# The start of a fused attention and feed-forward kernel rebuilt: maxima in two steps, narrow bias rows, a double-buffered layer norm, and new instruction orders

**Trace summary.** How to read it: one execution, slowest core, us unless ns; L and a number is a source line. 1 busy time by engine, 2 the same in 40 slices (tenths; PEclk the granted TensorE clock), 3 DMA queues, 4 the chain that set the end, 5 groups by cost and what they waited for, 6 DMA issues and landing times.

```text
span 2075.1 us, 59804 instructions
## 1 busy us (share of the span) xinstructions
PE 1883.9 (91%) x24328; PEld 1356.7 (65%) x24328; DVE 1245.8 (60%) x2138; ACT 1099.4 (53%) x1725; POOL 939.1 (45%) x961
## 2 busy tenths in 40 slices
PE   1368678999999999999999999999999999999998
PEld 0245444476777677777767676767777777767786
DVE  5766546565666756675566656666667566554322
ACT  2436778655555555564555555555555555554222
POOL 2524534444445544554454445554465445434422
PEclk9679889999999999999999999999999999999999
DMA  6654522156456654465565645664466454553543
GB/s 176 231 143 112 138 59 50 47 149 143 124 139 147 162 117 133 125 161 125 129 158 136 147 123 144 153 148 123 132 150 158 117 150 114 132 144 118 176 146 133
DMA packets 352481, 280.75 MB, mean 135 GB/s; under 512 B 284896, under 2 KB 286048, under 8 KB 351200
## 3 DMA queue, kind: packets, MB, share of 16 engines
q1 hardware_dynamic: 335712, 265.34, 49.0%
q10 hardware_dynamic: 16512, 11.64, 2.3%
HBM read 188.84 MB, written 20.97 MB: 101 GB/s over the span
## 4 chain that ended last, share of the span: by engine, by line
PE 67%; DMA 7%; POOL 7%; DVE 6%; issue 6%; SPq 4%; ACT 2%; POOLq 0%; DVEq 0%; ACTq 0%
PE ps L783 24%; PE ps L806 11%; PE ps L726 5%; PE ps L714 4%; PE ps L738 4%; PE ps L772 4%; PE ps L631 4%; PE ps L754 4%; DMA qT<-tok 3%; SPq L564 3%; PE ps L681 2%; DMA xT<-nhl 2%; PE ps L759 2%; DVE mx L1226 1%; PE ps L619 1%
## 5 line engine op out<-in xcount | busy, mean ns | idle before, releaser
L1346 POOL TENSOR_TENSOR pr<-p,pr 128x512 f16<-128x512 f32 x256 | 296.2, 1157 | 335.4 <-ACT p L950 335.4
L1226 DVE TENSOR_REDUCE mx<-ps 128x2 f32<-128x1024 f32 x256 | 310.8, 1222 | 202.7 <-PE ps L726 201.9
L783 PEld LDWEIGHTS ps<-x2T,gate_w 128*128 128x128 f16 x6144 | 363.0, 98 | 49.6 <-issue 3.5
L783 PE MATMUL ps<-x2T,gate_w 128*128 128x128 f16 x6144 | 386.3, 220 | 0.8 <-DVE gate_w L1174 0.4
L783 PE MATMUL ps<-x2T,up_w 128*128 128x128 f16 x6144 | 386.1, 220 | 0.0
L806 PE MATMUL ps<-room 128*128 128x512 f16 x1536 | 372.6, 380 | 5.4 <-DMA room<-down_mid 3.5
L944 ACT ACTIVATE pr<-ps,exp_scale 128x1024 f16<-128x1024 f32 x256 | 284.7, 1112 | 169.1 <-PE ps L738 165.9
L783 PEld LDWEIGHTS ps<-x2T,up_w 128*128 128x128 f16 x6144 | 352.6, 98 | 29.9 <-issue 21.5
L1374 POOL TENSOR_TENSOR room<-room 128x256 f16<-128x256 f32 x256 | 172.5, 674 | 309.7 <-ACT room L980 309.4
L1240 DVE TENSOR_TENSOR pr<-ps,pr 128x512 f16<-128x512 f32 x256 | 175.3, 685 | 153.5 <-ACT ps L955 153.4
L806 PEld LDWEIGHTS ps<-room 128*128 128x128 f16 x1536 | 141.5, 98 | 154.4 <-issue 9.1
(11 more groups left out here) (176 smaller groups left out, 2404.9 us busy)
## 6 DMA issues: line engine op xcount, KB each, us to landing
room<-down_mid SPq DMA_DIRECT2D x256, 512.0 KB, 3.4
xa<-in_x SPq DMA_DIRECT2D x32, 256.0 KB, 3.5
xr<-in_x SPq DMA_DIRECT2D x32, 256.0 KB, 3.4
y_mid<-xr SPq DMA_DIRECT2D x32, 256.0 KB, 2.4
room<-y_mid ACTq DMA_DIRECT2D x32, 256.0 KB, 2.9
out<-room SPq DMA_DIRECT2D x24, 256.0 KB, 2.5
x2T<-in_W_gate SPq DMA_DIRECT2D x5, 1024.0 KB, 5.9
gate_w<-in_W_down SPq DMA_DIRECT2D x4, 1024.0 KB, 8.7
```

The lines of the kernel that those rows point to most:

```text
L783: mm = nc.tensor.matmul(ffn_ps[i % 2][:, col:col + P], weights[:, j // 4, kt, pw, j % 4 * P:(j % 4 + 1) * P], x2T[:, px, kt, t * P:(t + 1) ...
L1226: nc.vector.tensor_reduce(mx[:, 2 * tp:2 * tp + 2, h], work[k], AX.X, ALU.max).then_inc(sm_freed.sem, 1)
L1346: nc.gpsimd.tensor_tensor(lo, p32[:], hi, ALU.subtract).then_inc(p_low.sem, 1)
```

**Old kernel.**

| | before |
|---|---|
| median of the timed runs | 2077.78 us |
| profiled execution, its own time | 2076.92 us |
| its span | 2075.1 us |
| TensorE busy | 1883.9 us (91%) |
| VectorE busy | 1245.8 us (60%) |
| ScalarE busy | 1099.4 us (53%) |
| GpSimd busy | 939.1 us (45%) |
| granted TensorE clock, mean | 0.97 |
| TensorE's share of the chain that ended last | 67% |

**Task.**

```python
x = x + ln(attn(ln(x)))
x = x + ln(ffn(ln(x)))

def attn(x):
    c_kv = x @ W_dkv + b_dkv                  # 512 -> 128
    v = c_kv @ W_uv + b_uv                    # 128 -> 512
    c_q = x @ W_dq + b_dq
    q = rotary(c_q @ W_qr + b_qr)
    k = rotary(x @ W_kr + b_kr)
    return softmax(q @ k.T / sqrt(32)) @ v @ W_o + b_o   # per head

def ffn(x):
    x = fwht(x * SU_ug) / 64
    up, gate = x @ W_up.T * (Ws_up * 64), x @ W_gate.T * (Ws_gate * 64)
    x = fwht(silu(gate) * up * SU_dp) / 64
    return x @ W_down.T * (Wscale_dp * 64)
```

**Patch.** The maxima of all attention weights but W_o are reduced over partitions first (aall) and scaled (asc); W_o follows in steps of its own (oall, asd). The bias rows are made on one partition: the high part on ScalarE (arh, brh), the low part by one VectorE instruction a row (row_low). In the first batch the layer norm has two buffers for its split tile, and ln1_in is two semaphores. The semaphores are primed by GpSimd and not by the DMA queue's engine (SP), which issues two weight loads ahead of that; the small vectors are loaded by SP (ldv) and not by ScalarE's queue. Raw chunks and gate weights have new places. Waits that hold only for the first batch leave the loop. All orders and the assignment of PSUM slots (UPPER) are new.

```diff
 FRONT = dict(
     PE="""
-        bos c.1 c.0 proj.0 v.0 v.1 proj.1 smax.0.0 dy.0 smax.0.1 smax.0.2 dy.1 smax.0.3 smax.0.4 dy.2 smax.0.5
...
+        bos c.1 c.0 proj.0 v.0 v.1 proj.1 smax.0.0 smax.0.1 smax.0.2 smax.0.3 smax.0.4 smax.0.5 smax.0.6 smax.0.7 dy.0
+        dy.1 st.0 dy.2 dy.3 st.1 av.0 dy.4 dz.0 smax.1.0 dy.5 st.2 dz.1 smax.1.1 dy.6 smax.1.2 av.1 av.2 st.3 dz.2
...
     ACT="""
-        xn.0 xn.1 xn.2 ash.0 ash.1 ash.2 ash.3 ash.4 ash.5 ash.6 ash.7 ash.8 ash.9 ash.10 ash.11 xn.3 c.1 cut.0 c.0
-        cut.1 v.0 cut.2 tk.0.0 tk.0.1 v.1 cut.3 dyh.0 tk.1.0 dyh.1 dyh.2 dyh.3 dyh.4 tk.1.1 exp.0 exq.0 exr.0 dyh.5
...
+        xn.0 xn.1 xn.2 xn.3 ash.0 ash.1 arh ash.2 ash.3 c.1 ash.4 ash.5 ash.6 ash.7 c.0 ash.8 ash.9 brh ash.10 ash.11
+        v.0 tk.0.0 tk.0.1 v.1 cut.0 cut.1 cut.2 cut.3 dyh.0 tk.1.0 dyh.1 exp.0 dyh.2 tk.1.1 exq.0 exr.0 dyh.3 exp.1
...
     DVE="""
-        init amx.0 amx.1 abias amx.2 hads xs.0 xs.1 amx.3 xn.0 xn.1 amx.4 xs.2 xn.2 amx.5 xs.3 mx.0 asc arow brow xn.3
-        mx.1 mx.2 mx.3 dmx mx.4 dsc c.1 mx.5 c.0 mx.6 proj.0 v.0 mx.7 v.1 mx.8 proj.1 smax.0.0 smax.0.1 dyl.0 smax.0.2
...
+        init xs.0 xs.1 amx.0 xn.0 xn.1 amx.2 amx.1 amx.4 abias xs.2 amx.3 mx.0 xs.3 xn.2 xn.3 asc amx.5 hads mx.1 mx.2
+        c.1 arow asd c.0 mx.3 dmx brow proj.0 v.0 dsc mx.4 mx.5 v.1 proj.1 smax.0.0 smax.0.1 smax.0.2 smax.0.3
...
     POOL="""
-        xs.0 xs.1 xn.0 xn.1 xs.2 aall xn.2 xs.3 asl.0 asl.1 asl.2 asl.3 asl.4 asl.5 asl.6 asl.7 asl.8 asl.9 asl.10
-        asl.11 xn.3 dall cut.0 cut.1 proj.0 cut.2 tok.0.0 tok.0.1 cut.3 proj.1 tok.1.0 fall tok.1.1 low.0 low.1 cut.4
...
+        xs.0 xs.1 xn.0 xn.1 xs.2 aall xs.3 xn.2 xn.3 asl.0 asl.1 oall asl.2 asl.3 asl.4 asl.5 asl.6 asl.7 asl.8 asl.9
+        dall proj.0 tok.0.0 tok.0.1 asl.10 asl.11 cut.0 cut.1 cut.2 cut.3 proj.1 tok.1.0 xs.0@1 tok.1.1 low.0 low.1
...
     SP="""
-        xl.0 xl.1 lda.0 lda.1 lda.2 lda.3 lda.4 xl.2 ln1.0 lda.5 ln1.1 xl.3 ldx.0 ldx.1 ln1.2 ldx.2 ldx.3 ldx.4 raw.0
...
+        lda.1 lda.0 ldx.0 xl.0 xl.1 ldv.2 lda.2 ldv.1 lda.4 ldx.1 ldv.0 lda.3 xl.2 lda.5 xl.3 ln1.0 ln1.1 ldv.3 ldv.4
+        ldx.2 ln1.2 ln1.3 ldx.3 ldx.4 raw.0 raw.1 ldx.5 stk.0.0 stk.0.1 raw.2 raw.3 ldx.6 ldx.7 xl.0@1 stq.0 stk.1.0
...
 ORDER = dict(
     PE="""
-        st.8 av.7 st.9 gate.4@-1 up.4@-1 down.2@-1 av.8 st.10 gate.5@-1 up.5@-1 down.3@-1 smax.2.0 av.9 gate.6@-1
+        av.7 st.8 gate.4@-1 st.9 up.4@-1 down.2@-1 gate.5@-1 st.10 av.8 up.5@-1 smax.2.0 down.3@-1 gate.6@-1 smax.2.1
...
-        for c in counts:
-            sp.sem_inc(c.sem, c.per)
-        sp.sem_inc(primed, 1)
...
+        ahead = next(i for i, (b, s) in enumerate(FRONT["SP"]) if s[0] != "lda" and not (s[0] == "xl" and s[1] < 2))
+        for b, s in FRONT["SP"][:ahead]:
+            parts[s[0]](b, *s[1:])
+        sp.wait_ge(primed, 1)
+        run(sp, "SP", parts, ahead)
...
     def raw_(b, k):
-        if k == 0:
-            sp.wait_ge(a_lo, A_N)
+        if k < 3:
+            sp.wait_ge(a_lo, 4 * k + 4)
...
-                turn(xT, 0, t, ln1_in)
+                turn(xT, t % 2 if first(b) else 0, t, ln1_in[t % 2])
...
     def proj(b, g):
-        pe.wait_ge(a_lo, 8)
-        pe.wait_ge(a_rows, 1)
-        pe.wait_ge(*ln1_in.at(b, 16 * T - 1))
+        if first(b):
+            pe.wait_ge(a_lo, 8)
+            pe.wait_ge(a_rows, 1)
...
+    def arh(b):
+        sc.wait_ge(a_second, 1)
+        for rows, i, factor in (((32, 96), 0, scale[:, C_KR:C_KR + 1]), ((0, 64), 1, tmp[:, 3:4])):
+            for r in rows:
+                ins = nc.scalar.activation(bias_qk[r:r + 1, :], b512[r:r + 1, i, :], ACT.Copy, scale=factor[r:r + 1, :])
+        ins.then_inc(r_hi, 1)
...
     def xn(b, t):
         sc.wait_ge(*x_n.at(b, t))
-        sc.wait_ge(*ln1_in.at(b, 16 * t - 1))
-        nc.scalar.activation(nhl[:, 0, 0, :], xa[:, t % 2, :], ACT.Copy).then_inc(x_hi.sem, 1)
+        prior = t - 2 if first(b) else t - 1
+        sc.wait_ge(*ln1_in[prior % 2].at(b, 16 * (prior // 2) + 15))
+        nc.scalar.activation(nhl[:, t % 2 if first(b) else 0, 0, :], xa[:, t % 2, :], ACT.Copy).then_inc(x_hi.sem, 1)
...
-    def bias_rows(dst, src, rows, factor1, factor2):
-        link(ts(src, src, factor1, factor2, ALU.mult, ALU.mult))
-        link(nc.vector.tensor_copy(parts[:, 0:256].bitcast(F16), src))
-        link(tt(parts[:, 256:512].bitcast(F16), src, parts[:, 0:256].bitcast(F16), ALU.subtract))
-        for r, half in zip(rows, range(2)):
-            ins = nc.vector.tensor_copy(dst[r:r + 1, :], parts[r:r + 1, 256 * half:256 * half + 256].bitcast(F16))
-        return ins
+    def row_low(dst, src, r, factor):
+        return stt(out=dst[r:r + 1, :], in0=src[r:r + 1, :], scalar=factor[r:r + 1, :], in1=dst[r:r + 1, :],
+                   op0=ALU.mult, op1=ALU.subtract)
...
     def aall(b):
-        pool.wait_ge(a_max, 1)
-        nc.gpsimd.partition_all_reduce(m_all, m_own, P, RMAX).then_inc(a_all, 1)
+        pool.wait_ge(a_max, 5)
+        pool.wait_ge(a_bias, 1)
+        nc.gpsimd.partition_all_reduce(m_all[:, 0:C_O], m_own[:, 0:C_O], P, RMAX).then_inc(a_all, 1)
+
+    def oall(b):
+        pool.wait_ge(o_max, 1)
+        nc.gpsimd.partition_all_reduce(m_all[:, C_O:C_ALL], m_own[:, C_O:C_ALL], P, RMAX).then_inc(o_all, 1)
```

**Predicted.** TensorE nearly fills the loop (584.22 of 600 us), so the change acts in the front, where TensorE stands idle. Terms: -30 - 10 + 10 - 8 - 4 = -42 us, giving 2036 us, range 2010 to 2060.

**Outcome.** Run time went down by 1.1%.

The kernel after took 2057.06 us (median of 4 runs, 2054.54 to 2058.91) against 2077.99 us (2077.76 to 2081.83): 20.9 us less, a ratio of 0.9889 with a 95% interval of 0.9868 to 0.9910. The profiled execution took 2057.66 us, its span 2055.8 us. The forecast was 2036 us, 2010 to 2060.

The account below looks back on a forecast made before the run.

Parts of the forecast that it names:

- The first projection starts near 48 us, 30 us earlier: Front: first projection starts once the first scaled weights and four transposes are there, about 48 us, not 78.58; -30 us.
- Another 10 us for the first score maxima: Front: token tiles no longer stand behind ScalarE's and GpSimd's weight splits before the first score maxima; some 10 us more.
- Three quarters of that reach the end: Front: of 40 us gained, the weight conversion, which moves less than attention, gives perhaps a quarter back; +10 us.
- The new order of the start wins some 8 us: Front, 240 to 320 us: no engine was full, so the new order may win some idle time; -8 us.
- The loop gives 4 us, or loses 8 us a batch by late queries: Loop: waits of 6 to 7 us per batch may change by 2 us either way; -4 us counted for all.
- that rival: Loop: new order makes transposed queries and scores late, 8 us more in seven batches; 2092 us; slower given 0.06.

**Why the prediction's range held, and its middle did not.**

**What made the kernel faster.** The main cause is the new order of steps in the weight conversion. In that part of the start ScalarE and TensorE now work at the conversion and at attention together: from 240 to 320 us ScalarE was busy 58.6 of the 80 us before and 79.1 after, TensorE 55.8 and 75.7. From the first split of W_down on GpSimd to the first output projection it took 277.1 us before and 244.1 us after. In ten kernels that stretch was 239.5 to 244.1 us with the new orders and 275.9 to 279.1 us with the old, whatever stood ahead of it. With the new orders alone, and every mechanism of the kernel before, the kernel took 2039.3 us against 2078.4 us; the stretch was 243.8 us there, and the loop, from the first to the last output projection, took 1546.2 us against 1567.8. With the new mechanisms and the new start, but the old orders from the conversion on, the kernel took 2124.4 us.

So the mechanisms earned nothing as a whole: with them the first output projection began at 343.9 us, without them at 344.3, and the kernel was 17.8 us slower with them. At the first output projection that nothing is a gain and a loss of some 12 us each: with the separate all-reduce for W_o undone and the other mechanisms kept, it began at 332.3 us.

**What took half of it back.** Two things, each undone in a kernel of its own.

- The two-step maxima add a fourth all-reduce over partitions on GpSimd. The profile gives it 0.38 us, but GpSimd stands still 5.89 us before and 9.26 us after it, and the low parts of the weights, and with them the reload of W_down (68.4 us and not 56.9), wait. With W_o's maximum back in the first all-reduce the kernel took 2044.6 us and not 2057.1 (9.6 us less by the ratios to the kernel before), the first transform of W_down began at 109.8 us and not 118.3, and the first output projection at 332.3 us and not 343.9. W_o was there in time: the first all-reduce started at 34.35 us with it and at 34.19 us without.
- At each of five turns of the loop TensorE stopped 1.8 to 3.9 us, ran three products, and stopped 3.2 to 4.6 us more: 33.1 us in all, 7.6 us before. With 32 idle instructions at the start of TensorE's program, and the unused semaphore that they count, the kernel took 2039.8 us, with one gap a turn and 13.3 us in all. So the place of the loop in the program decides it, which the change had moved: it leaves waits out of TensorE's lists and orders them anew. In the trace a 16,384-byte packet of a queue of the kind "instruction" starts at each of the ten gaps, and TensorE goes on 1.2 to 1.8 us after it has ended.

**The forecast's steps.** It added up 30 us from an earlier first projection, 10 us from the score maxima behind it, a quarter of that lost again, 8 us from the new order of the start and 4 us from the loop: 42 us. The span fell by 19.3 us.

- *The first projection starts near 48 us, 30 us earlier*: right. It started at 50.3 us, 28.3 us earlier (the bias rows that it took for 15 us had filled 16 us). Two of the causes it named are in the trace: the last normalization ends before the scales, and the bias rows take VectorE 0.75 us each. The third, an all-reduce that no longer waits for W_o, earned nothing.
- *Another 10 us for the first score maxima*: this step failed. They came 10 us earlier in all and not 40, because all-reduces on GpSimd now stood ahead of the low parts and of the rotary sum. The forecast did not count the holes around them, which could be read in the trace of the kernel before. Its timeline of GpSimd (start, length, operation, in brackets the idle time before it) at the first all-reduce, which is given 0.40 us and keeps the engine from 31.96 to 45.20 us:

```profile
31.41 0.55 POOL L1321 TENSOR_TENSOR rs<-ve,mhalf 128x1 f32<-128x1 f32 x1
37.63 0.40 POOL L1301 PARTITION_ALL_REDUCE v<-v  x1 [5.68 <-issue]
45.20 1.14 POOL L1329 TENSOR_TENSOR nhl<-xa,nhl 128x512 f16<-128x512 f32 x1 [7.17 <-issue]
```

- *Three quarters of that reach the end*: this failed in kind, not in size. The first scores do not set the end of the start; the weight conversion does. With one all-reduce moved behind the first tokens the scores began at 93.0 us and not 102.2, but the first split of W_down at 103.0 us and not 99.8, and the kernel took 2056.4 us, against 2057.1 without that edit. With that move made on top of the single all-reduce, the scores began 12.4 us earlier and the first output projection 0.1 us. With the last normalization moved ahead in the kernel before, the first projection began 22.4 us earlier, the scores and the first transform of W_down 7.9 us later, and the kernel was 7.0 us slower. The whole change began the first split of W_down 11.3 us later than before and its first transform 5.3 us later: where the forecast had 30 us to gain, the start lost.
- *The new order of the start wins some 8 us*: the right sign, mis-sized. It measured 27.0 us from the first transform of W_down on. Part of that is score tiles that now stand ahead of the transform; from the first split on it is 33.0 us, and 33.3 us in the kernel with the orders alone.
- *The loop gives 4 us, or loses 8 us a batch by late queries*: the wait for the queries fell from 16.8 to 8.9 us, so that rival did not come. Yet first to last output projection took 1566.9 us against 1567.8. That zero is a gain and a loss: with the program shifted by 32 instructions the same loop took 1549.8 us.

So the range held by luck, since two errors had opposite signs: a gain of 30 us at the start that did not reach the end stood against 27 to 33 us that came from the order behind it. The forecast had neither of the two side effects (12.5 and 17.2 us, each undone alone; both undone at once was not run). That 2036 us lay 21 us under the time is the balance of all these, and no one of them accounts for it.

**What stays open.** With the program shifted, the first output projection also came 4.6 us earlier, although the first transform of W_down began at the same time; the stretch ahead of it differs by as much among kernels with the same orders (239.5 to 244.1 us), so this may be no more than one execution against another. Nor is it settled why the old loop in the new mechanisms took 33 us more than in the old ones, of which the gaps at the turns explain 17. Which other part of the mechanisms pays for the 12 us was not tried alone, nor were the new orders without the new assignment of PSUM slots. The shifted kernels also have one semaphore more, and no kernel had that alone.

**What to carry to other kernels.**

Find the step whose start the end really follows before moving others: here two edits that brought the first projection 22 us or the first scores 9 us forward gained nothing, and one that brought the first weight split 8.5 us forward gained 10 to 12 us. Choose a mark that the change itself does not reorder. Count an operation by the hole around it in its engine's timeline and not by its own length. When a loop gets slower although its order and waits are better, look at its turn: gaps for which the profile shows no release, at the same product of the body each time, may be waits for the program. Compare them with the packets of the queue of the kind "instruction", and shift the program by a few idle instructions ahead of the loop.

**What the runs showed of the hardware.**

An all-reduce over partitions takes GpSimd out for some 13 to 16 us here, wherever its inputs and the work behind it were ready: 5.57 to 8.45 us idle before and 6.7 to 9.5 us after the 0.4 us or so that the profile gives it. The Trainium skill, GPSIMD Engine Reference, section 2.1 Instruction dispatch, tells of a load of about 6 us at the first call of a freshly loaded GpSimd kernel, with no instruction visible. The gap before agrees in size (5.57, 5.89, 7.93 and 6.09 us at the four of the kernel after), though no row names a load there; the one behind, and that it comes again at each of them, is this trace's.

A turn of the loop costs TensorE 1.2 to 4.0 us in one gap, and 3.2 to 4.6 us more when a second follows a few products later. The Trainium skill, Runtime: NRT & Kernel Launch, section Instruction fetch mechanics, says that a taken branch whose target is not in the fetched window has to wait for a fetch, and that instructions come in blocks of 256 with the next prefetched. The trace agrees: in the kernel after each of the ten gaps has its own packet of 16,384 bytes from a queue of the kind "instruction", and with the program shifted by 32 instructions each of the five. That the second gap goes with the shift fits a block's end three products behind the target, where the fetch was not hidden; where the blocks end in the program was not read. The gaps also cost clock: right behind the second gap, from 629.23 to 631.22 us, the granted clock was 0.50 of its upper level of 2.4 GHz, and the 24 products behind that took 2.00 us against 1.50 us ahead of the gaps. From 400 to 1720 us the mean was 0.98 with two gaps a turn, 0.99 with one after the shift, and 1.00 in the kernel before, with gaps of 1.2 to 2.2 us.
